# Row numbers of one-hot matmuls by broadcast DMA instead of TensorE, in a four-stage transformer kernel

**Trace summary.** How to read it: one execution, slowest core, us unless ns; L and a number is a source line. 1 busy time by engine, 2 the same in 40 slices (tenths; PEclk the granted TensorE clock), 3 DMA queues, 4 the chain that set the end, 5 groups by cost and what they waited for, 6 DMA issues and landing times.

```text
span 3074.7 us, 61824 instructions
## 1 busy us (share of the span) xinstructions
PE 2978.8 (97%) x22572; PEld 2576.9 (84%) x22572; DVE 1955.6 (64%) x4328; ACT 1294.6 (42%) x2412; POOL 1559.3 (51%) x1570
## 2 busy tenths in 40 slices
PE   7999999999799999999998999999999999999898
PEld 6888888888699999989996888888888888888686
DVE  5667666676577787878777455555555545555656
ACT  4445444454222222212222655555555555555322
POOL 7777777777777777777775222222222222221000
PEclk9999999999799999999999999999999999999899
DMA  3111111110101111100001111111111111110111
GB/s 87 42 41 27 41 21 40 41 20 11 21 16 16 19 16 16 16 15 10 16 5 36 42 41 41 41 41 41 53 49 41 41 41 41 41 41 28 52 51 35
DMA packets 161654, 102.44 MB, mean 33 GB/s; under 512 B 53584, under 2 KB 138832, under 8 KB 161488
## 3 DMA queue, kind: packets, MB, share of 16 engines
q1 hardware_dynamic: 118704, 89.52, 9.7%
q0 software_dynamic: 42784, 10.59, 3.5%
HBM read 93.15 MB, written 6.85 MB: 33 GB/s over the span
## 4 chain that ended last, share of the span: by engine, by line
PE 94%; DVE 4%; ACT 1%; issue 1%; DMA 0%; SPq 0%; DVEq 0%; ACTq 0%
PE bank L417 24%; PE bank L418 24%; PE bank L419 23%; PE bank L1007 18%; PE bank L578 2%; PE bank L996 1%; PE bank L1472 1%; DVE acc L1190 1%; DVE stats L258 0%; DVE plain_code L1286 0%; DVE x_lo L248 0%; DVE bf_code L1278 0%; PE bank L331 0%; ACT plain_a L647 0%; PE bank L981 0%
## 5 line engine op out<-in xcount | busy, mean ns | idle before, releaser
L811 POOL DMA_INDIRECT gathered_rows<-in_codebook_dram,codes_at x1272 | 1233.8, 970 | 384.3 <-issue 380.5
L1007 PE MATMUL bank<-bf_code 128*128 128x128 bf16 x10080 | 599.4, 219 | 2.8 <-DVE bf_code L1278 1.6
L1007 PEld LDWEIGHTS bank<-bf_code 128*128 128x128 bf16 x10080 | 571.4, 98 | 17.1 <-issue 13.3
L1742 POOL TENSOR_TENSOR rounded_c<-plain_c,rounded_c 128x512 fp32r<-128x512 f32 x128 | 174.4, 1363 | 637.5 <-ACT rounded_c L1551 637.4
L417 PE MATMUL bank<-x_hi,rounded_c 128*128 128x512 f32 x1024 | 413.9, 404 | 5.7 <-ACT plain_c L1572 2.8
L419 PE MATMUL bank<-x_hi,rounded_c 128*128 128x512 f32 x1024 | 405.3, 396 | 0.0
L418 PE MATMUL bank<-x_lo,rounded_c 128*128 128x512 f32 x1024 | 405.0, 396 | 0.0
L1146 ACT ACTIVATE fp_code<-bank 128x512 f16<-128x512 f32 x210 | 125.3, 597 | 511.8 <-PE bank L996 511.8
L1648 DVE TENSOR_TENSOR plain_c<-plain_c,bank 128x512 f32<-128x512 f32 x256 | 175.0, 684 | 234.2 <-PE bank L419 234.2
L417 PE MATMUL bank<-rounded_a 128*128 128x512 f32 (+3 forms) x768 | 274.8, 358 | 10.6 <-DVE rounded_a L749 8.1
L418 PE MATMUL bank<-rounded_a 128*128 128x512 f32 (+3 forms) x768 | 267.1, 348 | 0.0
(11 more groups left out here) (145 smaller groups left out, 5687.6 us busy)
## 6 DMA issues: line engine op xcount, KB each, us to landing
plain_c<-in_qkv_w_dram SPq DMA_DIRECT2D x96, 256.0 KB, 3.3
gathered_rows<-in_codebook_dram,codes_at POOLq DMA_INDIRECT x1272
plain_a<-in_w_q_dram SPq DMA_DIRECT2D x8, 1024.0 KB
plain_a<-in_w_o_dram SPq DMA_DIRECT2D x8, 1024.0 KB
plain_c<-in_gate_w_dram SPq DMA_DIRECT2D x32, 256.0 KB, 2.7
plain_c<-in_out_w_dram SPq DMA_DIRECT2D x32, 256.0 KB, 2.6
plain_c<-in_decay_dram SPq DMA_DIRECT2D x32, 256.0 KB, 2.7
coded_weights_dram<-gathered_rows POOLq DMA_DIRECT2D x10, 256.0 KB, 2.4
```

The lines of the kernel that those rows point to most:

```text
L811: e.indirect_dma_start(gathered_rows[0:m, k, c * CODE:(c + 1) * CODE], None, codebook, bass.IndirectOffsetOnAxis(ap=codes_at[0:m, k, c:c + ...
L1007: op = e.matmul(banks[G_BANK + q % 2][:, g * P:(g + 1) * P], row_hot[:, q % 2, b, g * P:(g + 1) * P], part[:, b, :], start=(b == 0 and n = ...
L1742: e.tensor_tensor(c_lo[k], c_stage[k], c_hi[k].bitcast(F32), ALU.subtract).then_inc(c_ready[k], 1)
```

**Timings so far.**

- median of three runs: 3079.09 us (3076.49 to 3085.01)
- profiled execution: 3076.27 us, span 3074.7 us, granted clock 0.988
- PE busy: 2978.8 us (97% of the span)
- DVE busy: 1955.6 us (64%)
- ACT busy: 1294.6 us (42%)
- POOL busy: 1559.3 us (51%)
- chain that ended last: PE 94%, DVE 4%, ACT 1%, issue 1%

**Task.**

```python
def _dequant(codebook, idx):                 # codebook (8192, 8)
    return codebook[idx].reshape(idx.shape[0], -1)
Wg = _dequant(codebook, idx_gate)            # (1376, 64) codes -> (1376, 512)
Wu = _dequant(codebook, idx_up)              # (1376, 64) codes -> (1376, 512)
Wd = _dequant(codebook, idx_down)            # (512, 172) codes -> (512, 1376)
h = silu(x @ Wg.T) * (x @ Wu.T)
out = h @ Wd.T
```

**Modification.** The row numbers no longer go through TensorE. The codes come a second time from DRAM, transposed by the host, and a broadcast DMA writes those of two rounds (1,024 codes) to all 128 partitions; ScalarE turns a code into its row number (scale 1/16, a shift, rounding to f16), and then issues the load of two pairs on. One-hots are made for two rounds at once, 1,024 columns per instruction, and picked rows go round four PSUM banks instead of two. All tiles pick 16 up columns (before 16 and 8 in turn), so there are 220 rounds instead of 210 and 1,232 gathers instead of 1,272. GpSimd's loop over tiles is unrolled, its codes are loaded once and stay, and its rows have two buffers; gate and up rows of a tile go out in one write and come back in one load. At a tile's start, TensorE now does four down matmul groups and then waits for the first one-hot.

```diff
-PICKED_UP = (16, 8)
+PICKED_UP = 16
+ROW_BASE = 1025
+ROUNDS = (N_CODES + PICKED_UP) // ROUND
+PAIRS = ROUNDS // 2
...
+            e.memset(row_shift[:], ROW_BASE - (LO - 1) / (2.0 * LO)).then_inc(zeroed, 1)
...
-                with e.Fori(0, (FT - 3) // 2) as i:
-                    body(i * 2 + 1, 1, False, False)
-                    body(i * 2 + 2, 0, False, False)
...
+                for t in range(FT):
+                    tile(t)
...
+            def load_row_codes(e, t, p):
+
+                now = t if isinstance(t, int) else e.snap(t)
+                e.dma_start(row_codes[:, p % 2, :].bitcast(I32),
+                            picked_rows[bass.ds(now, 1), p * PAIR:(p + 1) * PAIR].to_broadcast([P, PAIR])
+                            ).then_inc(row_codes_loaded[p % 2], 16)
...
                 def gather(t, par):
-                    def spread_rows(q):
-                        if late(t * rounds + q, 2):
-                            e.wait_ge(pick["spread_copied"], before + q - 1)
                         for g in range(ROUND):
-                            c = at + q * ROUND + g
-                            op = e.matmul(banks[U_BANK + q % 2][:, g * P:(g + 1) * P],
-                                          hi_half[:, c:c + 1].to_broadcast([P, P]), identity_h, start=True, stop=True)
-                        op.then_inc(pick["spread_made"], 1)
...
+                            at = (q % 2 * ROUND + g) * P
                             for b in range(HI_BLOCKS):
                                 for n, part in enumerate(parts):
-                                    op = e.matmul(banks[G_BANK + q % 2][:, g * P:(g + 1) * P],
-                                                  row_hot[:, q % 2, b, g * P:(g + 1) * P], part[:, b, :],
+                                    op = e.matmul(banks[G_BANK + q % PICK_RING][:, g * P:(g + 1) * P],
+                                                  row_hot[:, q // 2 % 2, b, at:at + P], part[:, b, :],
                                                   start=(b == 0 and n == 0), stop=(b == HI_BLOCKS - 1 and n == 2))
...
-                    e.wait_ge(pick["codes_ready"], t + 1)
-                    for q in range(2):
-                        if not is_int(t, 0):
-                            e.wait_ge(s["inner_done"], t * 2 - 1 + q)
-                        spread_rows(q)
-                        if late(t, 2):
-                            down_tile(t - 2, par, P, q)
                     if late(t, 2):
-                        down_tile(t - 2, par, P, 2)
-                        down_tile(t - 2, par, P, 3)
+                        for i in range(4):
+                            down_tile(t - 2, par, P, i)
...
+                def spread_copies(t, pairs):
+                    for p in pairs:
+                        e.wait_ge(row_codes_loaded[p % 2], 16 * (t * (PAIRS // 2) + p // 2 + 1))
+                        if late(t * PAIRS + p, 2):
+                            e.wait_ge(pick["hot"], t * PAIRS + p - 1)
+                        e.activation(spread[:, p % 2, :], row_codes[:, p % 2, :].bitcast(I32), ACT.Identity,
+                                     bias=row_shift[:], scale=1.0 / LO).then_inc(pick["spread_copied"], 1)
+                        if not (is_int(t, FT - 1) and p + 2 >= PAIRS):
+                            e.wait_ge(pick["spread_copied"], t * PAIRS + p + 1)
+                            e.sem_inc(may_load, 1)
+                            load_row_codes(e, t + (p + 2) // PAIRS, (p + 2) % PAIRS)
...
+                    def hot(p):
+                        e.wait_ge(pick["spread_copied"], t * PAIRS + p + 1)
+                        if late(t * PAIRS + p, 2):
+                            e.wait_ge(pick["picked"], t * ROUNDS + 2 * p - 2)
                         for b in range(HI_BLOCKS):
-                            op = e.tensor_scalar(row_hot[:, q % 2, b, :], spread[:, q % 2, :],
+                            op = e.tensor_scalar(row_hot[:, p % 2, b, :], spread[:, p % 2, :],
                                                  row_number[:, b:b + 1], None, ALU.is_equal)
```

More of the change, by code:

```diff
@@ L38 @@
 CODE = 8
-PICKED_UP = (16, 8)
+N_CODES = D // CODE
+PICKED_UP = 16
+GATHERED_UP = N_CODES - PICKED_UP
+ROW_BASE = 1025
 ROUND = SEQ // P
+ROUNDS = (N_CODES + PICKED_UP) // ROUND
+UP_ROUNDS = PICKED_UP // ROUND
+PAIRS = ROUNDS // 2
 NEG = -3.0e38
@@ L134, in base, with build @@
         return g * self.per[kind] + (self.first[kind] - self.per[kind])
[L137 to L162, removed]
+def build(nc, x, w_q, w_k, w_v, w_o, codebook, book_rows, idx, picked_idx, picked_rows, qkv_w, out_w, gate_w, norm_w,
+          decay, wf_gate, wf_up, wf_down, scales, out, wdram, phases="ABCD"):
     ctx = ExitStack()
@@ L177, in build @@
         pace = sb("pace", [1, 1])
-        pool_pace = sb("pool_pace", [1, 2])
         scale_sb = sb("scale_sb", [P, 3])
@@ L183, in build @@
         entry_number = sb("entry_number", [P, LO])
-        codes_at = sb("codes_at", [P, 2, D // CODE], U32)
-        gathered_rows = sb("gathered_rows", [P, 2, D])
+        row_shift = sb("row_shift", [P, 1])
+        codes_at = sb("codes_at", [P, FT, 2, N_CODES], U32)
+        gathered_rows = sb("gathered_rows", [P, 2, 2, D])
         stats = sb("stats", [P, TILES, 6])
@@ L190, in build, with arenas @@
         banks = [ctx.enter_context(nc.psum_tensor(f"bank{i}", [P, 512], F32)) for i in range(8)]
-        def arenas(name, r_cols, f_cols, h_cols=0):
+        def arenas(name, r_cols, f_cols, h_cols=None):
             stack = ExitStack()
@@ L215, in arenas @@
             if h_cols:
-                halves = [stack.enter_context(nc.sbuf_tensor(f"{t}_{name}", [P, h_cols], dt))
-                          for t, dt in (("bf16", BF16), ("fp16", F16))]
-                return cutter(rounded, r_cols), cutter(plain, f_cols), [cutter(h, h_cols) for h in halves], stack.close
+                halves = [stack.enter_context(nc.sbuf_tensor(f"{t}_{name}", [P, n], dt))
+                          for t, dt, n in (("bf16", BF16, h_cols[0]), ("fp16", F16, h_cols[1]))]
+                return (cutter(rounded, r_cols), cutter(plain, f_cols),
+                        [cutter(h, n) for h, n in zip(halves, h_cols)], stack.close)
             return cutter(rounded, r_cols), cutter(plain, f_cols), stack.close
@@ L368, in norm_stage @@
             return (lo, second_half) if turn else (None, None)
[L371 to L376, removed]
+        first_idx_loaded, idx_loaded = sem("first_idx_loaded"), sem("idx_loaded")
         def start_sync(e):
             if "B" in phases:
-                load_idx(e, 0, 0, first_idx_loaded)
-                load_idx(e, 1, 0, first_idx_loaded)
+                e.dma_start(codes_at[:, 0, :, :].bitcast(I32), idx[:, 0, :, :]).then_inc(first_idx_loaded, 16)
             e.dma_start(acc[:], x.rearrange("(t p) d -> p t d", p=P)).then_inc(x_loaded, 16)
+            if "B" in phases:
+                e.dma_start(codes_at[:, 1:FT, :, :].bitcast(I32), idx[:, 1:FT, :, :]).then_inc(idx_loaded, 16)
         const_step = sem("const_step")
@@ L779, in build @@
             gathered = [sem(f"gathered{k}") for k in range(2)]
-            written = [sem(f"written{k}") for k in range(2)]
-            N_CODES = D // CODE
-            paced = sem("paced")
+            written = sem("written")
+            GATHERED = (N_CODES, GATHERED_UP)
+            WRITTEN = sum(GATHERED) * CODE
             IN_FLIGHT = 8
             def gather_gpsimd(e):
[L788 to L796, removed]
-                    for k in range(2):
[L798 to L812, removed]
-                                                 ).then_inc(gathered[k], 16)
[L814 to L822, removed]
-                with e.Fori(0, (FT - 3) // 2) as i:
-                    body(i * 2 + 1, 1, False, False)
-                    body(i * 2 + 2, 0, False, False)
-                body(FT - 2, 1, False, False)
-                body(FT - 1, 0, False, True)
@@ new lines, in write, with tile @@
+                def write(t):
+                    for k in range(2):
+                        e.wait_ge(gathered[k], 16 * (t + 1) * GATHERED[k])
+                    e.dma_start(wdram[t, :, 0:WRITTEN],
+                                gathered_rows[:, t % 2, :, :].rearrange("p k c -> p (k c)")[:, 0:WRITTEN]
+                                ).then_inc(written, 16)
+                def tile(t):
+                    m = FLAST if t == FT - 1 else P
+                    if t == 0:
+                        e.wait_ge(first_idx_loaded, 16)
+                    if t == 1:
+                        e.wait_ge(idx_loaded, 16)
+                    if t >= 2:
+                        e.wait_ge(written, (t - 1) * 16)
+                    for k in range(2):
+                        for c in range(GATHERED[k]):
+                            e.indirect_dma_start(gathered_rows[0:m, t % 2, k, c * CODE:(c + 1) * CODE], None, codebook,
```

(179 more changed lines are left out.)

5 lines of the change are left out of this document (2 added, 3 removed).

**Forecast.** TensorE was taken to bound the kernel in the coded layer, about 820 to 1660 us. Spreads save 46 us, added rounds cost 27, tile starts save 5: 24 us less, 3055 us; expected 3056 us, range 3040 to 3076.

**Outcome.** New time over old: 0.9971, so close to no change.

| | before | after |
|---|---|---|
| median of 8 runs each | 3079.24 us (3075.23 to 3085.01) | 3069.74 us (3065.94 to 3077.87) |
| ratio to before, 95% interval | | 0.9971 (0.9960 to 0.9982) |
| profiled execution, span | 3074.7 us | 3064.1 us |
| TensorE, first to last one-hot round | 833.3 to 1639.7 us: 806.4 us | 830.9 to 1629.2 us: 798.3 us |

What follows compares the result with a forecast made beforehand.

Steps and rivals of the forecast that it cites:

- The spread removed, 46 us: TensorE in the coded layer: the 0.22 us spread of row numbers leaves the path in all 210 rounds, 46 us less.
- ten rounds added, 27 us: TensorE in the coded layer: every tile picks 16 up columns, adding ten rounds of 2.68 us, 27 us more.
- The start of a tile, 0.5 us in nine tiles: At tile starts, four down matmul groups go ahead of TensorE's 0.70 us wait for the multiplication: 5 us less in all.
- VectorE keeps up: VectorE in the one-hot rounds: four one-hots, mask and reduction need 2.62 us per round, against TensorE's 2.68 us.
- Stalls of some tenths per tile may eat some us: Accumulator additions fall in the same rounds as VectorE's one-hots; stalls of some tenths per tile may cost some us.
- GpSimd is not the limit: GpSimd's gathers: 40 fewer at 1.29 us each, so it ends 52 us earlier, more than TensorE gains.
- the slow case: Broadcast loads of 512 KB following at 6.6 us per pair: rounds of 3.3 us, about 3190 us; slower overall given 0.08.

**Why the prediction was right in its direction and wrong in its size.**

The main cause of the outcome: taking the spreads (the four small matmuls per round of 48 one-hot matmuls that spread the row numbers) off TensorE gave what was forecast, but 9 to 10 us of it were given back at once in waits of TensorE for VectorE. The accumulator additions that free the PSUM banks of the down matmuls stand behind VectorE's one-hots, now twice as long, and TensorE comes for these banks about 0.9 us sooner, since it no longer makes the spreads. Before, the first addition of a tile was 0.6 to 1.2 us early; now it is 0.5 us late. With only these additions moved ahead in VectorE's order, the changed kernel went from 3068.92 to 3059.93 us, 19 us less than the kernel before (3078.96 us); the same move in the kernel before gained nothing (3084.45 us).

Point by point:

- **The spread removed, 46 us, and ten rounds added, 27 us: right.** A round was forecast to fall from 2.90 to 2.68 us, and 15 rounds in a row took 40.22 us, 2.68 us each.
- **The start of a tile, 0.5 us in nine tiles: about right as a sum, by luck.** The forecast took it from a 0.70 us wait of TensorE for VectorE's multiplication. That wait belongs to tile 1, which has no down matmuls to do; in the kernel before, the list of TensorE's waits has it once. In the nine tiles with down matmuls, which the forecast meant, the time from the last round of one tile to the first of the next fell from 18.80 to 18.09 us. Of the 0.71 us, 0.44 us are two spreads, already counted, and 0.27 us come from the down matmuls going first: 2.4 us for nine tiles. Another 2.0 us came from a place that the forecast did not name: in the kernel before, later rounds of these tiles began up to 0.3 us late now and then, 0.0 to 0.6 us per tile, and after the change they do not.
- **VectorE keeps up because its work per round, 2.62 us, is below the 2.68 us of a round on TensorE: true and beside the point.** The work turned out smaller still, since four one-hots of 1,024 columns take 1.67 us for two rounds, so 0.84 + 1.38 = 2.22 us per round. VectorE has idle time in these rounds. TensorE waits all the same, twice in each of nine tiles, because the one addition that it needs stands late in the queue.
- **"Stalls of some tenths per tile may eat some us": this is the step that failed.** The cause was named, the accumulator additions in the same rounds, but it stood outside the sum, which put it at nothing. It is 1.07 us per tile: 73.60 us with the wait, 72.53 us with the additions moved ahead, between the last rounds of neighbouring tiles. For nine tiles that is 9.6 us. The danger could have been read off before: four down groups and one round take TensorE 12 x 0.23 + 2.68 = 5.4 us, while two sets of double one-hots (2.5 us each, by twice the old), a multiplication, two subtractions and the addition (about 0.6 us each) would take VectorE 7.4 us. With the shorter one-hots that came (1.67 us a set) it was 5.66 us, still more.
- **GpSimd is not the limit: right.** Its last gather was at 1605.3 us, 44 us earlier (forecast 52 us), and nothing waited for it.
- **Broadcasts of the row numbers come too late, the slow case: it did not happen.** VectorE idled 0.0 us before its one-hots in the whole layer.

A pair of tiles without a jump shows the sum best. It took 149.1 us before; by the forecast 38 x 0.22 - 2 x 2.68 + 2 x 0.5 = 4.0 us less, 145.1 us. It took 147.2 us after, and 145.1 us with the additions moved ahead. So the arithmetic held once the new wait was gone.

The ledger of the two profiled executions: 24 us forecast, less 9.6 us for the additions, less 3.7 us for the jumps back of the tile loop (9.8 us after, 6.1 us before), less 1.6 us for a fall of the clock at the start of tile 1, and 2.4 us more because the first round began that much earlier. That makes 11.5 us; the spans differ by 10.6 us. Of the 0.9 us left, 0.7 us lie at the start of tile 1: its first round began 18.01 us after the last of tile 0, against 17.73 us before, though two spreads of 0.22 us were gone. Only the 9.6 us are shown by a run to belong to the change. The jumps cost 8.2 us in another trace of the same kernel and 5.6 us in that with the additions moved ahead, tile 1 kept its full clock in two of the four traces of the changed kernel and its variants, and the first round began anywhere from 830.9 to 837.6 us in them, so these terms vary from one execution to the next.

**What to carry to other kernels.**

That an engine's work per round is below the bottleneck's does not show that it keeps up: where it does several things in order, follow the one that the bottleneck needs next, and count what stands ahead of it in the queue. Whoever makes an instruction longer to save fixed costs should look at what is queued behind it, above all at the releases of a small ring of buffers. Whoever makes the bottleneck faster also takes away the time by which such releases were early: here both came together. In this kernel two lines moved in VectorE's order were worth about as much as the change itself. A reserve ("may eat some us") for a wait that is already named should be worked out from the same rows and put into the sum.

**What the runs showed of the hardware.**

- A one-hot from f16 to bf16 costs little per column: the shortest of 512 columns took 332 ns, of 1,024 columns 466 ns, so 512 more columns cost 134 ns, 3.8 columns per ns. The Trainium skill, "VectorE: DVE Perf Modes", in "The perf-mode tier table", gives tensor_scalar on bf16 data in SBUF its 4x mode, 693 ns for 2,048 elements. The traces come near that figure: 466 ns and two more steps of 134 ns make 734 ns for 2,048 columns, an estimate.
- The jump back of this tile loop is dear. TensorE and VectorE stood still together at both jumps, TensorE 2.65 and 3.91 us and VectorE 2.3 and 2.5 us in one trace, and there the granted clock then fell: matmuls of 512 columns that follow one another every 0.23 us at full speed came every 0.43 us, the lower of its two levels, 1.2 GHz instead of 2.4, for 3 to 5 us. With the loop written out both were gone and the kernel took 6.5 us less. The Trainium skill, "Runtime: NRT & Kernel Launch", in "Instruction fetch mechanics", says that a taken branch out of the code at hand waits for its target to be fetched by DMA. The runs agree in that the wait goes with the jump; none shows the fetch itself.
- A wait of TensorE of about the same length was followed by a lower clock in one trace and not in another. The first rounds of tile 1, in the changed kernel and then in its second trace (stretch, length, busy time of PE, PEld, DVE, ACT and POOL, granted clock, DMA share, GB/s):

```profile
900.00:904.00 4.00, 2.41 (x26) 2.42 (x27) 4.00 (x10) 2.80 (x3) 3.08 (x4) 0.75 0.66 220
904.00:908.00 4.00, 4.00 (x63) 4.00 (x61) 1.69 (x3) 1.15 (x1) 3.09 (x4) 0.83 0.66 170
```

```profile
900.00:904.00 4.00, 1.56 (x16) 1.04 (x15) 2.94 (x7) 2.02 (x3) 3.09 (x4) 1.00 0.39 137
904.00:908.00 4.00, 4.00 (x76) 4.00 (x74) 3.50 (x7) 1.98 (x2) 3.39 (x3) 1.00 0.72 229
```

TensorE had waited 2.43 us for the first one-hot in the first of them. Such terms of one to two us are better taken from several traces than from one.
